# Adding the own-token term of a linear-attention layer on TensorE instead of VectorE, with a new order of value rows

## What was changed

`outputs_out` goes from VectorE to ScalarE and becomes a plain copy of `o_bank` into `ocT`. The own-token term is now added on TensorE: at the start of each half of `o_bank` a 128x128 matmul of `cvT` with the new permutation matrix `by_value` opens the accumulation, and the 32-wide matmuls of the tiles add to it. The order of value rows is changed from (k, h, j) to (h, j, k), with `wv`, `u_head`, `pick` and `value_of` laid out to fit, so that the values are stored to DRAM by one DMA instead of two.

```diff
--- before.py
+++ after.py
@@ -256,7 +256,8 @@
         tgate = sb("tgate", [P, 1])
         ident = sb("ident", [P, P])
         head_of = sb("head_of", [P, HP])
-        u_head = sb("u_head", [P, C, NG, HP, NJ])
+        u_head = sb("u_head", [P, C, HP, DK])
+        by_value = sb("by_value", [P, P])
         by_head = sb("by_head", [P, P])
         pick = sb("pick", [P, NJ, P // NG])
         mhalf = sb("mhalf", [P, 2 * H])
@@ -321,10 +322,10 @@
         folded, gate_folded, tanh_gate = sem("folded"), sem("gate_folded"), sem("tanh_gate")
         vec_turned, cols_made = sem("vec_turned"), sem("cols_made")
         N_CONST = 6
-        N_FOLDED, N_GATE_FOLDED = C + 3 + C * C, 4
+        N_FOLDED, N_GATE_FOLDED = 2 * C + 4, 4
 
         x_in, xm_in, cx_in, xr_in = (flag(n, 16) for n in ("x_in", "xm_in", "cx_in", "xr_in"))
-        v_out, out_done = flag("v_out", 32), flag("out_done", 32)
+        v_out, out_done = flag("v_out", 16), flag("out_done", 32)
         vb_in = [flag(f"vb_in{n}", 32) for n in range(4)]
 
         var_done = [flag(f"var_done{n}") for n in range(5)]
@@ -380,9 +381,7 @@
 
             def store_v(b):
                 sp.wait_ge(*Dn.emptied("v", b))
-                for c in range(C):
-                    dst = one(v_d, b).rearrange("o (c q k) t -> c (o k) q t", c=C, k=NG)[c]
-                    sp.dma_start(dst, vT[:, c, :]).then_inc(v_out.sem, 16)
+                sp.dma_start(rows_of(v_d, b), vT[:]).then_inc(v_out.sem, 16)
 
             def spread_v(b, u):
                 c, j = divmod(u, NJ)
@@ -589,6 +588,12 @@
                     act.wait_ge(*rS_done.at(f - 1))
                 evacuate("r", f, rT[:])
 
+            def outputs_out(a):
+                act.wait_ge(*rS_used.at(a))
+                if later(a):
+                    act.wait_ge(*Dn.filled("oR", a - 1))
+                act.activation(ocT[:], o_bank[:], ACT.Copy).then_inc(o_free.sem, 1)
+
             def rows_out(a):
                 if later(a):
                     act.wait_ge(*og_done.at(a - 1))
@@ -661,6 +666,8 @@
                     softmax(e, 7, 0)
                 if b is not None:
                     context_keys(b, 3)
+                if a is not None:
+                    outputs_out(a)
                 if e is not None:
                     turned(e, 6, 1)
                     softmax(e, 7, 1)
@@ -835,17 +842,9 @@
                 dve.wait_ge(*Dn.filled("c", b))
                 dve.wait_ge(*Dn.emptied("v", b))
                 if later(b):
-                    dve.wait_ge(*o_free.at(b - 1))
+                    dve.wait_ge(*rS_used.at(b - 1))
                 dve.tensor_tensor(cvT[:], Dn.tile("c")[:].rearrange("p (c t) -> p c t", c=C), vT[:], ALU.mult
                                   ).then_inc(Dn.free_sem("c"), 1)
-
-            def outputs_out(a):
-                dve.wait_ge(*Dn.emptied("c", a))
-                dve.wait_ge(*rS_used.at(a))
-                if later(a):
-                    dve.wait_ge(*Dn.filled("oR", a - 1))
-                dve.tensor_tensor(ocT[:], o_bank[:].rearrange("p (c t) -> p c t", c=C), cvT[:], ALU.add
-                                  ).then_inc(o_free.sem, 1)
 
             def gate_(b):
                 dve.wait_ge(*Dn.emptied("g", b))
@@ -971,24 +970,23 @@
                 dve.wait_ge(const_made, N_CONST)
                 dve.wait_ge(cols_made, 1)
                 heads_wide = head_of[:].unsqueeze(2).to_broadcast([P, HP, DK])
-                heads_mid = head_of[:].unsqueeze(1).unsqueeze(3).to_broadcast([P, NG, HP, NJ])
                 for f in range(C):
-                    dve.tensor_scalar(u_head[:, f], heads_mid, col("u", f), None, ALU.mult).then_inc(folded, 1)
+                    dve.tensor_scalar(u_head[:, f, :, :], heads_wide, col("u", f), None, ALU.mult).then_inc(folded, 1)
                 dve.scalar_tensor_tensor(center.rearrange("p (h j) -> p h j", h=HP), heads_wide, -1.0 / DK,
                                          ident[:].rearrange("p (h j) -> p h j", h=HP), ALU.mult, ALU.add
                                          ).then_inc(folded, 1)
-                dve.tensor_copy(value_of.rearrange("p (k h j) -> p k h j", k=NG, h=HP),
-                                ident[:].rearrange("p (h k j) -> p k h j", k=NG, h=HP)).then_inc(folded, 1)
+                dve.tensor_copy(value_of.rearrange("p (j h) -> p j h", h=HP),
+                                ident[:].rearrange("p (h j) -> p j h", h=HP)).then_inc(folded, 1)
+                dve.tensor_copy(by_value[:].rearrange("p (k j h) -> p h j k", k=NG, h=HP),
+                                ident[:].rearrange("p (h j k) -> p h j k", h=HP, k=NG)).then_inc(folded, 1)
                 link(dve.memset(pick[:], 0.0))
                 for j in range(NJ):
-                    ins = dve.tensor_copy(pick[:, j, :].rearrange("p (h l) -> p h l", h=HP)[:, :, j], head_of[:])
+                    ins = dve.tensor_copy(pick[:, j, j * HP:(j + 1) * HP], head_of[:])
                 ins.then_inc(folded, 1)
                 dve.wait_ge(front_in, N_FRONT)
                 for c in range(C):
-                    for n in range(C):
-                        dve.tensor_copy(wv[:, c, n * P:(n + 1) * P].rearrange("p (k h j) -> p k h j", k=NG, j=NJ),
-                                        wv_raw[:, c, n * P:(n + 1) * P].rearrange("p (h k j) -> p k h j", k=NG, j=NJ)
-                                        ).then_inc(folded, 1)
+                    dve.tensor_copy(wv[:, c, :].rearrange("p (g j k) -> p g j k", j=NJ, k=NG),
+                                    wv_raw[:, c, :].rearrange("p (g k j) -> p g j k", j=NJ, k=NG)).then_inc(folded, 1)
 
             def fold_gate():
                 dve.wait_ge(loaded, N_LOADS)
@@ -1011,8 +1009,6 @@
                     read_state(s, 0)
                 if e is not None:
                     head_rec(e, 7)
-                if a is not None:
-                    outputs_out(a)
                 if s is not None:
                     own_token(s)
                 if f is not None:
@@ -1200,7 +1196,7 @@
                 claim("c", b)
                 for c in range(C):
                     ins = pe.matmul(Dn.tile("c")[:, c * T:(c + 1) * T],
-                                    lhsT=u_head[:, c].rearrange("p k h j -> p (k h j)"), rhs=rk[:, c, :],
+                                    lhsT=u_head[:, c, :, :].rearrange("p h j -> p (h j)"), rhs=rk[:, c, :],
                                     start=True, stop=True)
                 ins.then_inc(Dn.full_sem("c"), 1)
 
@@ -1208,12 +1204,15 @@
                 c, j = divmod(u, NJ)
                 cols_c = slice(c * T, (c + 1) * T)
                 if j == 0:
-                    if c == 0 and later(b):
-                        pe.wait_ge(*o_free.at(b - 1))
+                    if c == 0:
+                        pe.wait_ge(*Dn.emptied("c", b))
+                        if later(b):
+                            pe.wait_ge(*o_free.at(b - 1))
+                    pe.matmul(o_bank[:, cols_c], lhsT=by_value[:], rhs=cvT[:, c, :], start=True, stop=False)
                 pe.wait_ge(*rS_done.at(b, u + 1))
                 for k in range(NG):
                     ins = pe.matmul(o_bank[k * P // NG:(k + 1) * P // NG, cols_c], lhsT=pick[:, j, :],
-                                    rhs=rS[u % 2][:, k, :], start=j == 0, stop=j == NJ - 1)
+                                    rhs=rS[u % 2][:, k, :], start=False, stop=j == NJ - 1)
                 ins.then_inc(rS_used.sem, 1)
 
             def turn_outputs(a):
```

## The computation

```python
def step(S, inps):
    rt, kt, vt, dt = inps
    kv = kt[..., :, None] * vt[..., None, :]
    o = jnp.einsum('bhk,bhkv->bhv', rt, S + u[None, :, :, None] * kv)
    S = dt[..., None] * S + kv
    return (S, o)
...
o = (o - mean) * jax.lax.rsqrt(var + EPS_GN) * gn_w + gn_b
o = (o * g.reshape(B, T, H, dk)).reshape(B, T, D)
x = x + o @ Wo
...
x = x + _L0_xattn_ref(_layernorm(x, axis=-1), ctx_1024, ...)
...
```

## Baseline

| | before |
|---|---|
| time, median of 3 (lowest to highest) | 2121.61 us (2121.18 to 2126.25) |
| profiled execution, its own time | 2121.61 us |
| span of the profile | 2119.9 us |
| PE (TensorE matmul) busy | 1825.2 us, 86% |
| PEld (weight load) busy | 1291.3 us, 61% |
| DVE (VectorE) busy | 1608.9 us, 76% |
| ACT (ScalarE) busy | 1144.8 us, 54% |
| POOL (GpSimd) busy | 450.5 us, 21% |

### Its profile

The page is one execution under the profiler, slowest core; times in us unless marked ns, Lnnn a source line. Parts: engine busy times, 40 slices in busy tenths (PEclk is TensorE's granted clock), DMA queues, the critical chain, the costliest instruction groups (busy, mean ns, idle before and its releaser), DMA issues. The chain is left out here.

```text
span 2119.9 us, 32484 instructions
## 1 busy us (share of the span) xinstructions
PE 1825.2 (86%) x10108; PEld 1291.3 (61%) x10108; DVE 1608.9 (76%) x3124; ACT 1144.8 (54%) x2825; POOL 450.5 (21%) x324
## 2 busy tenths in 40 slices
PE   3579999999999999999999999989955757888885
PEld 2256777777777777777777777767732224555553
DVE  4989787887877878787887877863237958888886
ACT  1125666666666666666666666666644424334432
POOL 1122112121221212112121221211000013333332
PEclk8689999999999999999999999999986869888887
DMA  6422222222122221213222122200012100100000
GB/s 220 99 70 69 66 58 82 61 69 71 48 78 66 68 73 49 74 57 81 60 69 70 49 79 65 70 20 16 11 47 69 40 20 26 45 30 30 30 32 28
DMA packets 71996, 125.30 MB, mean 59 GB/s; under 512 B 5402, under 2 KB 52484, under 8 KB 71684
## 3 DMA queue, kind: packets, MB, share of 16 engines
q1 hardware_dynamic: 70500, 123.41, 20.6%
q10 hardware_dynamic: 1440, 1.18, 0.2%
HBM read 103.60 MB, written 16.78 MB: 57 GB/s over the span
## 5 line engine op out<-in xcount | busy, mean ns | idle before, releaser
L867 DVE TENSOR_TENSOR_SCAN a_state<-a_dT,a_state 128x256 f32<-128x256 f32 x512 | 352.2, 750 | 7.3 <-ACT a_dT L585 0.3
L467 POOL TENSOR_TENSOR a_rstd<-a_var,a_mhalf 128x2 f32<-128x2 f32 x80 | 111.0, 1388 | 861.0 <-DVE a_var L932 432.4
L629 ACT ACTIVATE a_ex<-a_S,a_nmax 128x256 f32<-128x256 f32 x512 | 238.2, 477 | 49.0 <-DVE a_nmax L943 47.2
L943 DVE TENSOR_REDUCE a_nmax<-a_S 128x2 f32<-128x512 f32 x256 | 162.9, 677 | 120.0 <-PE a_S L1287 119.9
L648 ACT ACTIVATE a_exT<-a_X 128x512 f32<-128x512 f32 x256 | 153.1, 598 | 183.5 <-PE a_X L1301 182.0
L638 ACT ACTIVATE a_ex<-a_ex,a_erec 128x256 f32<-128x256 f32 x512 | 217.1, 500 | 7.6 <-DVE a_erec L948 7.6
L1316 PE MATMUL a_V<-a_exT,a_xv 128*64 128x256 f32 x1024 | 141.8, 398 | 42.2 <-ACT a_exT L648 42.2
L859 DVE TENSOR_TENSOR a_state<-a_state,a_kT 128x1024 f32<-128x1024 f32 x128 | 162.9, 1273 | 14.2 <-DMA a_state<-v_scratch 14.2
L1301 PE MATMUL a_X<-a_ident,a_ex 128*128 128x128 f32 x1024 | 156.8, 276 | 12.5 <-ACT a_exT L648 9.0
L878 DVE TENSOR_TENSOR a_rS<-a_state,a_rT 128x1020 f32<-128x1020 f32 x128 | 155.6, 1216 | 7.0 <-DVE a_state L867 2.4
L1301 PEld LDWEIGHTS a_X<-a_ident,a_ex 128*128 128x128 f32 x1024 | 123.3, 141 | 50.3 <-issue 18.2
(11 more groups left out here) (293 smaller groups left out, 3588.5 us busy)
## 6 DMA issues: line engine op xcount, KB each, us to landing
a_state<-v_scratch SPq DMA_DIRECT2D x128, 512.0 KB
a_x<-in_x SPq DMA_DIRECT2D x16, 256.0 KB, 11.8
v_scratch<-a_vT SPq DMA_DIRECT2D x32, 128.0 KB
a_xm<-in_x SPq DMA_DIRECT2D x16, 256.0 KB, 2.8
a_cx<-in_ctx SPq DMA_DIRECT2D x16, 256.0 KB, 3.0
a_xr<-a_xw SPq DMA_DIRECT2D x16, 256.0 KB, 2.5
x_scratch<-a_x SPq DMA_DIRECT2D x16, 256.0 KB, 6.1
y_scratch<-a_y SPq DMA_DIRECT2D x16, 256.0 KB, 2.1
```

What stands on the lines that cost most here:

```text
L629: ins = act.activation(ex[n % 4][:, t, :], s_bank[i][:, t * T:(t + 1) * T], ACT.Exp, bias=nmax[:, n, t:t + 1], accum_out=esum[:, n, t:t + 1])
L867: ins = dve.tensor_tensor_scan(state[u % 4][:, k, :], dT[:, u // NJ, :], state[u % 4][:, k, :], 0.0, ALU.mult, ALU.add)
L943: dve.tensor_reduce(nmax[:, 2 * p + i, :], s_bank[i][:].rearrange("p (t k) -> p t k", t=TT), AX, ALU.max, negate=True).then_inc(nmax_done. ...
```

## Timing with the edit

Run time went up by 0.65%.

| | before | after |
|---|---|---|
| time, median of 5 (lowest to highest) | 2121.61 us (2119.41 to 2126.25) | 2135.51 us (2133.96 to 2140.81) |
| ratio after to before | | 1.0065, 95% interval 1.0046 to 1.0084 |
| profiled execution, its own time | 2121.61 us | 2139.39 us |
| span of the profile | 2119.9 us | 2137.7 us |
| first row turn to last row turn (TensorE, `turn_outputs`) | 95.2 to 1429.2 us | 93.0 to 1439.4 us |

The account below looks back on a forecast made before the run. The prediction took TensorE to bound the kernel where the change acts, in about 14 of 16 rounds. Its terms, +14 for matmuls, -4 for the wait, -1.5 for filling rounds, summed to +8.5 us: 2130 us, range 2121 to 2140.

Parts of the forecast that it names:

- TensorE bounds the steady rounds, at full clock: Steady rounds of about 87 us: TensorE busy 84.5 us at full granted clock, VectorE 70, ScalarE 56.
- Two matmuls cost 1.0 us a round: Start of each output-bank half: two added 128x128 matmuls cost TensorE 1.0 us a round, +14 us over 14 rounds.
- No further gap, since they follow matmuls of the same shape: Ahead of the new matmuls: no added issue gap; about 0.4 us before the 32-wide read-out matmuls is already paid.
- The wait for VectorE's addition goes, 0.3 us a round: TensorE's 0.29 us wait for VectorE goes as idle ScalarE takes over the 0.66 us work: -4 us over 14 rounds.
- The filling rounds give back 1.5 us: In the one or two filling rounds set by VectorE, its shorter row of work gives back some 1.5 us.
- The single store is hidden: The one store of the values in place of two is hidden by loads running far ahead.
- Set-up copies move the same number of elements: In set-up, the copies move as many elements as before; no term in the sum.
- The way to the other side, VectorE's order sets the round, 2111 us: Late softmax maxima set the round; 16 additions of 0.66 us leave the path: about 2111 us; chance of faster 0.10.

## Afterwards

### Why the direction was right and the size too small

The forecast was 2130 us, 8.5 us more, within 2121 to 2140 us; measured were 2135.51 us, 13.9 us more with an interval of about 10 to 18 us. The main cause is the one it named: on a TensorE that sets the round, each round got two more 128x128 matmuls over 256 columns in float32. With those two matmuls alone taken out again, the kernel took 2123.84 us where the kernel before had a median of 2123.32 us in 21 runs (ratio 0.9997, 0.9980 to 1.0014), and the steady round fell from 91.68 to 90.84 us where it had been 90.88 us.

- *TensorE bounds the steady rounds, at full clock.* Right in the main. It was busy for 84.6 of 87 us before and 84.4 after, while VectorE's busy time fell by 1.4 us per window and the round still grew by 0.80 us. But in one stretch of 10.3 us, from the own-token matmul (`u_head`) to the last weighing of sequence e, VectorE's order set the pace; the new matmuls stand outside it.

- *Two matmuls cost 1.0 us a round.* A little too much: 0.43 us each by start-to-start times, 0.86 us together, and 0.84 us by their removal. The estimate divided the printed 1.99 us of four matmuls by four, but printed lengths overlap: the next group started after 1.83 us, and after 1.73 us where the four followed others of the same shape, which is 0.43 us each.

- *No further gap, since they follow matmuls of the same shape.* Right: the start of the 32-wide matmuls moved by 0.43 us and no more. In a steady round the weight loads showed an issue gap, mostly of 0.33 to 0.41 us and in a few places of 0.17 us, where the width or height of the tile changed, and there was such a change ahead of the 32-wide matmuls with and without the new ones. The Trainium skill, "TensorEngine Tiling (Array Packing)", Key Properties, says that changing the tiling mode drains TensorE; by that rule a full-shape matmul put behind full-shape ones is free of a drain, and the trace agrees: none of the 32 new matmuls or their weight loads has an issue gap ahead of it.

- *The wait for VectorE's addition goes, 0.3 us a round.* This step failed in what it left out. The wait did go, and the time from the own-token matmul to the scores shortened by 0.56 us, more than forecast. But 0.50 us of it came back at the last weighing of sequence e, where TensorE's wait for turned weights rose from 0.43 to 0.93 us. Those weights hang on a chain that, after the change, begins at TensorE's own-token matmul: own-token product, statistics, keys and scans and the maximum on VectorE, then the exponential on ScalarE and the turned weights. Removing the addition let VectorE reach the product sooner, only to wait 0.64 us for that matmul, so the maximum came 7.53 us after it instead of 7.58 us. With the statistics of sequence f put ahead of the product in the changed kernel, VectorE no longer idled there, the wait fell to 0.28 us and the round from 91.68 to 91.06 us (2130.31 us in all). With the copy put back on VectorE instead, the round stayed at 91.69 us. So the saving was 0.06 us a round, not 0.3, and the move to ScalarE had no part in it.

- *The filling rounds give back 1.5 us.* Not borne out. The row behind it, 34.6 us of waits in nine places, counts an idle time once for the matmuls and once for their weight loads: TensorE's matmuls on `o_bank` waited 15.7 us in three places for VectorE's `rS`. After the change they waited 5.6 us for `rS` and 11.0 us for the own-token product `cvT`, which the new matmuls read, 16.6 us together. The first row turn came 2.0 to 2.3 us earlier, but nothing of that lasted: the second own-token matmul started at 90.8 and 90.5 us before and 91.1 us after, and the third at 164.9 and 163.0 us before and 163.2 us after, within the scatter of the same program.

- *The single store is hidden.* With the new row order, the single store and ScalarE's copy, but without the two matmuls, the kernel took as long as before. The store alone was not tried.

- *Set-up copies move the same number of elements.* Not quite: the copy that makes `by_value` is new, and took 0.28 us.

- *The way to the other side, VectorE's order sets the round, 2111 us.* This did not happen, but it named something real. VectorE's order does set TensorE's wait at the last weighing of sequence e, yet with the addition gone VectorE stood waiting for TensorE's own-token matmul, and only the statistics put in front turned the freed 0.66 us into a round shorter by 0.62 us.

The sum with the measured terms is 14 rounds x (0.86 - 0.06) = 11.2 us, where the forecast had 8.5. Its errors partly cancelled, which was luck: the cost was put 2.0 us too high, the removed wait 3.2 us and the filling rounds 1.5 us too high as savings. From the start of the program to the last row turn (`turn_outputs`), which holds all that the change touches, two profiles of the kernel before took 1429.2 us each and one of the kernel after 1439.4 us, 10.2 us more. The rest of the 13.9 us between the medians is within what one and the same program scatters: its part behind the last row turn took 690.7 us in one profile and 698.4 us in another, and two sets of runs of the kernel before had medians of 2121.61 and 2123.32 us. Open is whether the rest of the change gains a little in the first and last rounds: without the two matmuls the last row turn came at 1424.1 us, but that is a single profile, and over ten runs the time was that of the kernel before.

### What to carry to other kernels

Here work moved off an engine with slack onto the engine that sets the round cost its full length in every round: 0.43 us for one 128x128 matmul over 256 float32 columns, as no later wait of TensorE took it up. Before counting a removed wait as gained, follow the next wait of the same engine back to where its chain begins; if that lies ahead of the removed wait, most of the gain comes back there. Where an engine idles for an input at the head of such a chain, independent work put in front of it can be what makes removed work pay: here removing 0.66 us from VectorE saved 0.06 us a round, and a swap of two neighbours on top of it took off another 0.62 us. The swap was not tried in the kernel before.

### What the runs showed of the hardware

The unchanged part behind the last row turn took 690.7 and 698.4 us in two executions of the same kernel, while the steady rounds of both agreed within 0.02 us (90.88 and 90.89). In those steady rounds TensorE was granted full clock (1.00, 2.4 GHz). In the last 540 us or so, where it was busy for about seven tenths of the time with waits between, the granted clock went back and forth between that level and the low one (0.50, 1.2 GHz): in the first of the two executions it read 0.50 from 1585 to 1609 us, after TensorE had stood idle, and 1.00 from 1625 to 1637 us, after a row of matmuls without a pause. Its mean over this stretch was 0.82 in the first execution and 0.81 in the second. The first new matmul of the kernel after ran at the low clock, and its two records took 1.22 us instead of 0.59 us.
